# A fused cross-attention and mixture-of-experts kernel: the units of an attention turn placed by a table in quarters of a step

## What was changed

Each unit now has three places, on TensorE, ScalarE and VectorE, in quarters of a step, from the table `PLAN` (`LATE_PLAN` in the last turn); the single tasks of VectorE and ScalarE have theirs in `TASKS`. V2 and V3 of a batch are filled at the beginning of its own turn instead of the end of the turn before. GB runs one turn later, and a new unit GY does it for the last batch in the tail. VectorE takes the two maxima of a pair of steps one after the other. `choose` is cut in two, with `weigh` as a task of its own. `UB`, `TB` and `OB`, the numbers of banks, keep their values of 2, 1 and 2. Waits at a turn's start name the units that they need. The diff is cut to its core:

```diff
@@ -44,20 +44,47 @@
 PROJ = ["TX", "TC", "Q0", "Q1", "L0", "L1", "X0", "X1", "X2", "X3", "V0", "V1", "V2", "V3"]
+PLAN = {
+    "R3": (1.25, 1.25, 1.75), "WO0": (2.5, None, 2.5), "WO1": (3.5, None, 4.25), "V2": (0.25, 0.0, None),
+    "V3": (0.5, 0.75, None), "LS": (5.5, None, 5.0), "GB": (4.5, None, 4.75), "TX": (5.5, 5.75, None),
+    "TC": (5.75, 6.5, None), "Q0": (6.75, 6.75, 6.5), "Q1": (7.75, 8.25, 8.5), "L0": (8.75, 8.75, 9.25),
+    "L1": (11.0, 11.0, 10.75), "X0": (11.25, 13.25, 12.0), "X1": (12.5, 13.5, 12.5), "X2": (12.75, 14.5, 13.5),
+    "X3": (13.0, 16.5, 14.0), "V0": (15.0, 15.0, None), "V1": (15.5, None, 17.25), "R0": (7.0, 7.5, 8.5),
+    "R1": (11.5, 11.5, 12.75), "R2": (14.5, 15.0, 17.0), "RX": (10.25, 10.75, None), "RS": (11.25, None, 12.0),
+    "GT": (16.5, None, 18.25)}
+LATE_PLAN = dict(PLAN, **{
+    "RX": (9.5, 10.25, None), "RS": (11.0, None, 10.75), "GT": (16.5, None, 18.5)})
+TASKS = {
+    "stats": 0.5, "xhat": 2.75, "route": 5.25, "xn": 7.5,
+    "gap": 12.5, "weigh": 16.5, "sums": 5.5}
+LATE_TASKS = dict(TASKS, **{
+    "route": 6.75, "xn": 8.5, "gap": 14.25, "weigh": 14.5})
+SPLITS_AT = [7.0, 13.0]
+VALUES = ["V2", "V3"]
+NEXT = ["TX", "TC", "Q0", "Q1", "L0", "L1", "X0", "X1", "X2", "X3", "V0", "V1"]
+SUMS = ["R0", "R1", "R2"]
 OUT = ["R3", "WO0", "WO1"]
-RECIP = ["R0", "R1", "R2"]
-ROUTE = ["RX", "RS", "GT", "GB"]
-FIRST_AT = [("TX", 4), ("TC", 5), ("Q0", 6), ("R0", 7), ("Q1", 7), ("L0", 8), ("L1", 9), ("X0", 10), ("R1", 11), ("X1", 11),
-            ("X2", 12), ("X3", 13), ("V0", 14), ("R2", 15), ("V1", 15), ("V2", 16), ("V3", 17)]
-MID_AT = [("R3", 1), ("WO0", 2), ("WO1", 4), ("TX", 5), ("TC", 6), ("Q0", 7), ("R0", 7), ("Q1", 8), ("L0", 8), ("L1", 9),
-          ("X0", 9), ("RX", 10), ("X1", 10), ("R1", 11), ("RS", 11), ("X2", 12), ("X3", 13), ("GT", 14), ("V0", 15),
-          ("R2", 15), ("V1", 16), ("GB", 16), ("V2", 17), ("V3", 17)]
-LS_AT = [MID_AT[0], MID_AT[1], ("LS", 3)] + MID_AT[2:]
-LAST_AT = [("R3", 1), ("WO0", 2), ("LS", 3), ("WO1", 4), ("R0", 7), ("RX", 9), ("R1", 11), ("RS", 12), ("GT", 14), ("R2", 15), ("GB", 16)]
-START_AT = [(u, 0) for u in PROJ]
-TAIL_AT = [(u, 0) for u in OUT + ["LS"] + ROUTE + ["LZ"]]
+ROUTE = ["RX", "RS", "GT"]
+LISTED = ["LS", "GB"]
+def planned(plan, *groups):
+    units = sum(groups, [])
+    return sorted(((u, plan[u][0]) for u in units), key=lambda unit: unit[1])
+START_AT = [(u, 0) for u in PROJ if u not in ("V2", "V3")]
+FIRST_AT = planned(PLAN, VALUES, NEXT, SUMS)
+SECOND_AT = planned(PLAN, VALUES, OUT, NEXT, SUMS, ROUTE)
+MID_AT = planned(PLAN, VALUES, LISTED, OUT, NEXT, SUMS, ROUTE)
+LAST_AT = planned(LATE_PLAN, VALUES, LISTED, OUT, SUMS, ROUTE)
+TAIL_AT = [(u, 0) for u in ("R3", "LS", "GB", "WO0", "WO1", "RX", "RS", "GT", "GY", "LZ")]
 SB = 3
 PB = 3
+UB = 2
+TB = 1
+OB = 2
 LAST_STEP = STEPS + 3
...
@@ -80,26 +107,35 @@
     def bank(self, u):
-        return self.index(u) % 2
+        return self.index(u) % UB
     def before(self, u):
-        return self.index(u) // 2
+        return self.index(u) // UB
     def nth(self, u):
         return self.index(u) + 1
-    def freed_before(self, bank, left=0):
-        return (self.units_before + 1 - bank) // 2 - left
     def due(self, s):
         return [u for u in self.units if self.at[u] == s]
+    def plan(self):
+        return PLAN if self.has_next else LATE_PLAN
+    def tasks(self):
+        return TASKS if self.has_next else LATE_TASKS
+    def evacuated_at(self, s, engine):
+        return [u for u in sorted(self.units, key=self.index) if self.plan()[u][engine] == s]
+    def previous(self):
+        return turn_of(self.b - 1)
 def turn_of(b):
-    plans = [START_AT, FIRST_AT, MID_AT] + [LS_AT] * (B - 3) + [LAST_AT, TAIL_AT]
+    plans = [START_AT, FIRST_AT, SECOND_AT] + [MID_AT] * (B - 3) + [LAST_AT, TAIL_AT]
     return Turn(b, plans[b + 1], sum(len(plan) for plan in plans[:b + 1]), b < B - 1, b > 0)
...
@@ -123,6 +159,11 @@
+def values_of(t, u):
+    return t.parity if u in ("V2", "V3") else 1 - t.parity
 def xlo_before(t):
...
@@ -144,13 +185,12 @@
     if not t.has_prev:
-        return [(0, s // 3 - 1)] if s in (3, 6, 9, 12) else []
+        return [(0, int(s) // 3 - 1)] if s in (3.75, 6.75, 9.75, 12.75) else []
     if t.has_next:
         it, j = divmod(t.b - 1, 2)
-        return [(1 + it, 2 * j + (s == 14))] if s in (5, 14) else []
-    return [split for at, split in zip(LATE_STEPS, LATE_SPLITS) if at == s]
+        return [(1 + it, 2 * j + n) for n, at in enumerate(SPLITS_AT) if at == s]
+    return [split for at, split in zip(LATE_STEPS, LATE_SPLITS) if at + 0.75 == s]
...
@@ -450,10 +490,9 @@
             sp.wait_ge(pv_done, STEPS // 2 * (B - 1))
-            for n in range(2):
-                sp.wait_ge(unit_freed[n], last_turn().freed_before(n))
-            sp.wait_ge(kx_lo, IC * B)
             for i, e in enumerate((E - 3, E - 2)):
+                if e == E - 2:
+                    sp.wait_ge(unit_filled, last_turn().nth("V3"))
                 sp.dma_start(whole(e)[:, 0:2 * FF].rearrange("p (c f) -> p c f", c=KC),
...
@@ -499,12 +538,12 @@
-            def split_x(nth):
-                for n, i in enumerate((1, 0)):
-                    pool.drain()
-                    pool.wait_ge(x32_ready, nth + n)
-                    G.tensor_tensor(xT[:, 1, i], x32, xT[:, 0, i], ALU.subtract).then_inc(xlo_ready, 1)
+            def split_x(nth, n):
+                i = 1 - n
+                pool.drain()
+                pool.wait_ge(x32_ready, nth + n)
+                G.tensor_tensor(xT[:, 1, i], x32, xT[:, 0, i], ALU.subtract).then_inc(xlo_ready, 1)
...
@@ -524,17 +563,20 @@
             norm_in(1)
-            split_x(1)
+            split_x(1, 0)
+            split_x(1, 1)
             split_kx(0, 0)
             norm_in(2)
-            split_x(3)
+            split_x(3, 0)
+            split_x(3, 1)
             split_kx(1, 1)
             for it in range((B - 2) // 2):
                 for j in range(2):
                     t = mid_turn(it, j)
                     norm_in(2 * t.b + 1)
-                    split_x(2 * t.b + 3)
+                    split_x(2 * t.b + 3, 0)
                     norm_route(2 * t.b + 2)
+                    split_x(2 * t.b + 3, 1)
                     split_kx(t.b + 1, 1 - t.parity)
...
@@ -603,7 +645,7 @@
                 elif u[0] == "V":
-                    last = nc.scalar.activation(v[nxt][:, int(u[1]), :], bank[:], ACT.Copy, scale=1.0 / (SX * SW))
+                    last = nc.scalar.activation(v[values_of(t, u)][:, int(u[1]), :], bank[:], ACT.Copy, scale=1.0 / (SX * SW))
                 elif u[0] == "R" and u[1].isdigit():
...
@@ -618,6 +660,10 @@
                     act.wait_ge(whole_loaded[e - (E - 3)], 32)
+                if e == E // 2 and n == 0:
+                    act.wait_ge(xhat_ready, B)
+                if e == E - 3 and n == 0:
+                    act.wait_ge(unit_filled, last_turn().nth("V3"))
                 if isinstance(e, int) and e >= E - 2:
...
@@ -628,30 +674,35 @@
+            def planned_here(t, s):
+                for u in t.evacuated_at(s, 1):
+                    evacuate(t, u)
+                if t.has_prev and s == t.tasks()["gap"]:
+                    exp_gap(t)
+                for e, n in splits_due(t, s):
+                    split_hi(e, n)
             def turn(t):
                 for s in range(LAST_STEP):
-                    for e, n in splits_due(t, s):
-                        split_hi(e, n)
+                    planned_here(t, s)
                     if 2 <= s < STEPS + 2:
                         i = s - 2
                         act.wait_ge(pt_filled, STEPS * t.b + i + 1)
                         j, r = divmod(i, 2)
                         if STEPS // 2 * t.b + j >= 2:
                             act.wait_ge(pv_done, STEPS // 2 * t.b + j - 1)
-                        nc.scalar.activation(pT[:, j % 2, r], psT[:], ACT.Copy).then_inc(pt_ready, 1)
+                        nc.scalar.activation(pT[:, j % 2, r], psT[i % TB][:], ACT.Copy).then_inc(pt_ready, 1)
+                    planned_here(t, s + 0.25)
                     if s < STEPS:
                         hh, q = step_at(s)
                         act.wait_ge(negmax_ready, STEPS * t.b + s + 1)
                         nc.scalar.activation(p[:, s % PB], psS[s % SB][:], ACT.Exp, bias=negmax[:, s:s + 1],
                                              accum_out=rowsum[:, t.parity, q, hh:hh + 1]).then_inc(exp_done, 1)
-                    for u in [u for u in t.due(s - 1) if u[0] == "X"] + [u for u in t.due(s) if u[0] != "X"]:
-                        evacuate(t, u)
-                        if u == "RS":
-                            exp_gap(t)
+                    planned_here(t, s + 0.5)
+                    planned_here(t, s + 0.75)
             act.sem_inc(exp_done, 2)
-            act.sem_inc(pt_ready, 1)
+            act.sem_inc(pt_ready, TB)
             act.sem_inc(xlo_ready, 1)
...
@@ -669,9 +720,6 @@
```

(135 more changed lines are left out.)

## The computation

```python
def xattn(x, latents, ...):       # x: the context (8, 256, 256); latents: the layer-normed x (8, 256, 256)
    xn = layer_norm(x, gamma_x, beta_x);  ln = layer_norm(latents, gamma_l, beta_l)
    q = heads(ln @ Wq) * 64 ** -0.5                                  # 8 heads of 64
    k_x, v_x = halves(xn @ Wkv);  k_l, v_l = halves(ln @ Wkv)
    k = concat([rope(heads(k_x)), heads(k_l)]);  v = concat([heads(v_x), heads(v_l)])    # 512 keys
    return unheads(softmax(q @ k.T) @ v) @ Wo

def ffn(x, W1, b1, W2, b2, Wr, br):     # 8 experts, the best 2 of them, inner width 1024, 2048 tokens
    scores = x @ Wr + br
    weights = softmax of the scores of the two best experts
    return sum over e of weights[:, e] * (gelu(x @ W1[e] + b1[e]) @ W2[e] + b2[e])

x = x + xattn(ctx_1024, _layernorm(x), ...)
x = x + ffn(_layernorm(x), ...)
```

## The kernel as it stood

| | |
|---|---|
| time, median of 3 runs | 799.98 us (797.36 to 801.27) |
| the profiled execution, its own time | 799.13 us |
| its span | 797.3 us |
| mean granted clock of TensorE | 0.939 |
| TensorE matmul, busy | 637.4 us (80%) |
| VectorE, busy | 481.3 us (60%) |
| ScalarE, busy | 416.5 us (52%) |
| GpSimd, busy | 149.7 us (19%) |

### Profiler output for the unedited kernel

One profiled execution on the slowest core, in us unless ns is written; L12 is line 12 of the kernel. 1 busy time (PEld: TensorE's weight loads), 2 busy tenths in 40 slices (PEclk: granted clock), 3 DMA queues, 4 the chain that ended last, 5 costly groups with the idle time before them and its releaser, 6 DMA issues.

```text
span 797.3 us, 18293 instructions
## 1 busy us (share of the span) xinstructions
PE 637.4 (80%) x6327; PEld 489.8 (61%) x6328; DVE 481.3 (60%) x1171; ACT 416.5 (52%) x1028; POOL 149.7 (19%) x204
## 2 busy tenths in 40 slices
PE   1969878798698788788788786453999999999960
PEld 1547556366366456456456454343999999999950
DVE  4456467366566566566665668744766666666635
ACT  3376565365364374464465477401656555555536
POOL 2120121020020020021011000002333333333320
PEclk9999999799999999999999999665999999999995
DMA  8311010002001002002002072100111111111118
GB/s 287 121 32 49 1 64 5 0 2 67 2 1 67 1 1 68 1 2 67 1 1 67 28 258 73 53 14 28 40 46 53 39 53 46 46 53 41 51 34 316
DMA packets 28421, 43.39 MB, mean 54 GB/s; under 512 B 3832, under 2 KB 21056, under 8 KB 28352
## 3 DMA queue, kind: packets, MB, share of 16 engines
q1 hardware_dynamic: 23168, 31.69, 12.0%
q0 software_dynamic: 3840, 10.49, 4.1%
q10 hardware_dynamic: 1360, 0.53, 0.2%
HBM read 33.40 MB, written 9.44 MB: 54 GB/s over the span
## 4 chain that ended last, share of the span: by engine, by line
issue 57%; PE 27%; POOLq 9%; DMA 2%; ACT 2%; DVE 2%; DVEq 0%; SPq 0%; POOL 0%; ACTq 0%
PE psO L1230 13%; PE psS L1218 10%; PE psT L1218 3%; POOLq L512 3%; POOLq L488 2%; ACT weights L718 2%; POOLq L505 1%; PE proj L1206 1%; POOLq L518 1%; DMA yrows<-early,yids 1%; POOLq L491 1%; DMA tables<-in_tables 1%; DMA weights<-yrows 0%; POOLq L486 0%; DMA early<-xrows,wcol 0%
## 5 line engine op out<-in xcount | busy, mean ns | idle before, releaser
L1061 PE MATMUL proj<-weights 128*128 128x256 f16 (+1 forms) x960 | 149.3, 309 | 38.5 <-ACT early L606 10.2
L645 ACT ACTIVATE early<-psS,negmax 128x512 f32<-128x512 f32 x128 | 87.9, 687 | 119.0 <-DVE negmax L893 118.9
L1061 PEld LDWEIGHTS proj<-weights 128*128 128x128 f16 x960 | 93.3, 101 | 79.0 <-issue 15.8
L1230 PE MATMUL psO<-weights,early 128*128 x936 | 108.6, 273 | 0.4 <-DVE early L1030 0.4
L641 ACT ACTIVATE early<-psT 128x512 f32<-128x512 f32 x128 | 76.3, 596 | 60.4 <-PE psT L1164 58.1
L893 DVE TENSOR_REDUCE negmax<-psS 128x1 f32<-128x512 f32 x128 | 85.8, 680 | 34.7 <-PE psS L1155 34.7
L1164 PE MATMUL psT<-tables,early 128*128 128x128 f32 x512 | 82.6, 285 | 22.6 <-ACT early L641 22.6
L1230 PEld LDWEIGHTS psO<-weights,early 128*128 128x128 f16 x936 | 88.1, 98 | 11.3 <-issue 0.9
L1164 PEld LDWEIGHTS psT<-tables,early 128*128 128x128 f32 x512 | 57.6, 143 | 55.0 <-issue 46.8
L693 ACT ACTIVATE early<-psS,b1cur 128x128 f32<-128x128 f32 x236 | 67.2, 369 | 39.5 <-PE psS L1218 39.4
L1218 PE MATMUL psS<-early 128*128 128x128 f16 x1416 | 87.1, 221 | 0.0
(11 more groups left out here) (158 smaller groups left out, 902.8 us busy)
## 6 DMA issues: line engine op xcount, KB each, us to landing
stage<-in_W SPq DMA_DIRECT2D x24, 512.0 KB, 4.0
weights<-in_W SPq DMA_DIRECT2D x4, 1024.0 KB, 6.8
weights<-yrows SPq DMA_DIRECT2D x8, 512.0 KB, 6.9
xrows<-xhl SPq DMA_DIRECT2D x8, 256.0 KB, 2.3
out<-x_all SPq DMA_DIRECT2D x8, 256.0 KB, 3.5
x_all<-in_x SPq DMA_DIRECT2D x1, 1792.0 KB, 10.3
weights<-in_ctx SPq DMA_DIRECT2D x1, 1792.0 KB, 14.8
weights<-in_Wkv SPq DMA_DIRECT2D x2, 512.0 KB, 6.4
```

The lines of the kernel that those rows point to most:

```text
L645: nc.scalar.activation(p[:, s % PB], psS[s % SB][:], ACT.Exp, bias=negmax[:, s:s + 1], accum_out=rowsum[:, t.parity, q, hh:hh + 1]).then_i ...
L1061: last = mm(out, left[:, a, c], right[:, b, c], start=(n == 0 and c == 0), stop=(n == 2 and c == KC - 1))
L1230: last = mm(psY[i], hs[i][:, xs, c, :], weights[:, bass.ds(base + (ws * FC + c) * D, D)], start=(n == 0 and c == 0), stop=(n == 2 and c == ...
```

## Timing with the edit

Change in run time: -9.0%.

| | before | changed |
|---|---|---|
| median of 4 runs | 798.67 us (797.08 to 801.27) | 727.06 us (726.06 to 727.97) |
| ratio, 95% interval | | 0.910 (0.9069 to 0.9131) |
| span of the profiled execution | 797.3 us | 726.2 us |
| TensorE busy | 637.4 us (80%) | 622.1 us (86%) |

A forecast was written before the change was run, and what follows sets the result against it. TensorE was taken to set the pace; 5.6 us in each of six middle turns (34 us), 2 us in the first and 1 us worse in the last gave 35 us gain and 765 us, range 742 to 786.

The forecast's parts named there:

- TensorE bounds the turns: In one middle attention turn of 64 us, TensorE sets the pace: busy 52.67 us, the other 11.3 us idle.
- The end of the turn: Middle turn's end: moving GT's chain behind every maximum and pairing maxima saves 3.2 us idle and 1.4 us slow matmuls.
- The start of the next turn: Turn's beginning: V2, V3 and GB move to where TensorE waits for the first exponentials, gaining about 1.5 us.
- The middle: Around 300 to 304 us, where the norm precedes a maximum: about 1 us gained of 1.85 us idle.
- new waits with two banks: Middle turn, two projection banks: R1 waits behind X0 and RS behind RX, costing an estimated 1.5 us.
- the one stretch that stood out in its windows: The four us from 300 on in a middle turn, where TensorE works 2.15 us and idles 1.85.
- Six middle turns at 5.6 us: All six middle turns: each gains 5.6 us net, 34 us together.
- The first turn 2 us: First turn, which has no routing: it may gain 2 us.
- the last 1 us worse: Last turn: VectorE and ScalarE near full and two more units to do, counted 1 us worse.
- The way to the other side: Exponentials late by 0.35 us in 128 steps: 45 us lost against 35, 810 us; chance of over 0.5% slower 0.10.

## Looking back

### Why the direction was right and the size was not

The kernel took 727.06 us after 798.67, 71.6 us less; 765 us had been forecast, with a range of 742 to 786, so the gain was twice the forecast and outside the range.

**The main cause** is the order in which each engine does its work, and two parts of the change, of about the same size, carry it. The first is the units' new places: the kernel before with paired maxima alone took 770.30 us, the changed kernel with V2 and V3 moved back took 737.16, and the 33.1 us between them are those of the new places, with GB's move and the cut of `choose`. Most of it lies before GT in the turn: with only these places put back to whole steps the changed kernel took 757.19 us, 30.1 more. The second is that VectorE takes two maxima together: alone it brought the kernel before from 799.13 to 770.30 us, 28.8 less, and with single maxima again the changed kernel took 758.51, 31.5 more. Moving V2 and V3 into their own turn is third: moved back, the kernel took 737.16 us, 10.1 more. Which of the first two is larger the runs do not decide. With all places but the last turn's put back it took 774.89 us, 47.8 more, but there VectorE also waits for a weight split that ScalarE makes half a step later than in the kernel before, and TensorE waits 2.40 us for GT's bank, where it waited 0.50.

In the traces most of it is time in which TensorE waited. Each engine works through its list in order, and an instruction that waits holds up those behind it, above all the emptying of one of the two projection banks, for which TensorE then stands idle. In a middle turn TensorE was idle 10.7 us and is now idle 2.8. Its busy time fell by 2.4 us, of which about 2.0 is the clock: in the kernel before with paired maxima a middle turn at the full clock was busy for 48.6 us, after 50.6 in the kernel before.

The Trainium skill, PSUM — Partial Sum Buffer, section "Engine vs sequencer instructions", says that the queues of ScalarE, VectorE and GpSimd are strictly first in, first out, and that matmuls start and complete in program order. The trace agrees: in turn 3 of the kernel before, ScalarE copied the bank of Q1 only behind an exponential that had waited 3.40 us for its maximum.

**TensorE bounds the turns, and its idle time is the prize.** Right. Its busy share of a middle turn went from 50.6 of 61.4 us to 48.3 of 51.0.

**The end of the turn: 3.2 us of idle behind the routing chain, and 1.4 us of slow matmuls.** The mechanism was right, and the first size too: the gap of 3.16 us ahead of V1 is gone, already with paired maxima alone. But those took the slow clock away only from there: with pairs alone, in four of the six middle turns 24 matmuls behind another gap, of 2.10 us, ran at it, in up to 4.46 us instead of 2.79. In the changed kernel the clock is 1.00 in every turn but the last, which is worth about 2.0 us per turn, not 1.4.

**The start of the next turn: 1.5 us by V2, V3 and GB.** Right in mechanism and near in size. The gap was 1.31 us in the kernel before, is gone in the changed one, and is 1.31 us again with V2 and V3 moved back, when turns 2 to 6 take 1.6 us more each. GB was not moved back alone.

**The middle: 1 us of gain, less 1.5 us of new waits with two banks.** This is the step that failed, in size and in sign. The forecast counted the one stretch that stood out in its windows and set against it new waits that did not come. In the kernel before, eight gaps of 6.2 us in sum, from 0.23 to 2.11, lay between the turn's start and the gap ahead of V1. The changed kernel has 1.7 us there. With only the places before GT put back, gaps of 1.13, 0.98, 2.10 and 0.69 us stood there, turns 2 to 6 took 4.1 us more each, and the kernel took 757.19 us, 30.1 more.

The longest of these gaps shows how a quarter of a step acts. In turn 3 of the kernel before, ScalarE's copy of Q1 started at 241.55, behind the exponential of step 8:

```profile
240.87 0.69 ACT L645 ACTIVATE early<-psS,negmax 128x512 f32<-128x512 f32 x1 [3.40 <-DVE negmax L893]
```

The exponential waited 3.40 us for a maximum that stood behind the routing norm on VectorE; the bank, which L1 needs, came free late, and TensorE waited 2.11 us. The norm still stands ahead of that maximum, but the copy now stands at 8.25, ahead of the exponential, L1 stands at step 11 instead of 9, and TensorE does not wait for Q1's bank. This is read from the two traces; a run with this one place moved was not made. The new waits that had been feared (R1 behind X0, RS behind RX) are not in the trace of a middle turn. What did come new in turn 5 is small: 0.70 us for GpSimd's low part of the latents, 0.56 us for Q0's bank and 0.69 us for the last transposes' copy.

**Six middle turns at 5.6 us, 34 us.** They gave 66.8: turns 2 to 6 10.3 us each, and turn 1 15.1. Turn 1 had been counted like the others, though its clock was 0.92 and it took 64.6 us; it now runs at the full clock, and GB of batch 0 has left it for turn 2.

**The first turn 2 us, the last 1 us worse.** Turn 0 gave 3.9 us. Another 3.6 us came ahead of it, which the forecast left out; 2.3 of them go back to V2 and V3 of batch 0, which left the start (37.16 us with them moved back, 34.89 without). The last turn came out 1.34 us longer, near the forecast, and the tail, which has one more unit and was not in the forecast, 1.61 us. Whether the added units or new waits make them longer was not tried.

**The way to the other side**, exponentials made late by pairs of maxima, did not come about: ScalarE's waits for maxima fell from 83.4 to 5.3 us over five turns.

### What to carry to other kernels

On engines that work in order, list the gaps of the bounding engine over one whole period and follow each to the instruction that held up its releaser: the small ones summed to more here than the striking one. Work that does not need a late value (the emptying of a bank) belongs ahead of the instruction that waits for it, and long chains of another task belong behind the last instruction that others wait for. When a schedule is moved as a whole, price it from all idle time of the period, not from the gaps that can be explained one by one. And when a run is meant to put a part back, compare its gaps with those of the kernel that it should restore: here a gap of 2.4 us in two runs was in neither kernel, and by the trace it came from a split half a step late.

### What the runs showed of the hardware

TensorE's clock did not follow from the length of one gap. With paired maxima in the kernel before, the same 24 matmuls stand behind a gap of 2.10 or 2.11 us in each of the six middle turns; in turns 1 and 4 they took 2.79 us, at the full clock, and in the other four 4.09 to 4.46. The row of turn 4 (in turn 5 they took 4.46 us behind 2.10):

```profile
290.14 2.79 PE L1062 MATMUL proj<-weights 128*128 128x256 f16 x24 [2.11 <-DVE early L848]
```

A gap of about 1 us some eight us earlier does not tell them apart: both turns have one of 1.03 us there. In the changed kernel with single maxima twelve matmuls behind a gap of 2.50 us took 2.72 us in turn 2 and 1.47 in turns 5 and 6. In the kernel before every middle turn went the same way: the 24 matmuls behind 2.10 or 2.11 us took 2.79 us, and the six behind 3.16 us at the turn's end 2.71 to 2.74. And shorter gaps can do it: with V2 and V3 moved back, gaps of 1.31 and 0.94 us opened turns 5 and 6 alike, and the eight matmuls behind them took 1.97 us in turn 5 and 3.55 in turn 6, where the turn's mean clock was 0.97:

```profile
352.22 3.55 PE L1176 MATMUL proj<-early 128*128 128x256 f32 x8 [0.94 <-DVE early L918]
```

Between the two levels, 1.2 and 2.4 GHz, six matmuls of V1 took 2.74 and 1.46 us. The Trainium skill, TensorE: Matmul & The Clock Gate, section "What's actually happening", names these two levels and says that the clock is set by how busy TensorE has been recently. The traces agree in that each fall told here came right behind idle time of TensorE, and in that the changed kernel, whose turns 1 to 6 have no gap over 1.09 us, stays at 1.00 in them. What decides between equal gaps stays open.
